# Last pass of a routed expert layer: half of the row gathers land in a free region and VectorE adds them

### What does this kernel compute?

```
x = x + tanh(g_xattn) * xattn(layernorm(x))
x = x + tanh(g_ffn) * ffn(layernorm(x))

def ffn(x):                       # 2048 tokens x 512
    scores = sigmoid(gate_w @ x) + gate_b
    weights, indices = top_k(scores, 4)
    weights = weights / weights.sum(-1)
    shared = silu(x @ w1_shared) * (x @ w3_shared) @ w2_shared
    h = silu((x @ w1[e]) * (x @ w3[e]))            # for each expert e, hidden size 352
    routed = sum over the 4 chosen e of weight[e] * (h @ w2[e])
    return shared + routed
```

### What does the change do?

In the last pass (k = 3) only token tiles 0 to 7 are gathered with an add, as before. For tiles 8 to 15 POOL issues plain gathers into `landing`, a new name for the region of `xt_hi` and `xt_lo`, one eighth of it for each tile. These eight gathers have semaphores of their own (`row_landed`) and no wait in front. Behind its last tile step DVE waits for `row_landed[i]` and for the third pass of tile 8+i, adds `landing[:, i, :]` to `acc_tile(8+i)` and counts `row_added`. SP stores tiles 8 to 15, each behind its add; ACT's queue stores tiles 0 to 7.

```diff
+        row_landed = [sem(f"s_row_landed{i}") for i in range(TT // 2)]
+        s["row_added"] = sem("s_row_added")
+        landing = sb("landing", [P, TT // 2, D], F32, at=shifted_at)
...
-            for t in range(1, TT, 2):
-                sp.wait_ge(tile_gathered[t], 16 * TOPK)
+            for t in range(TT // 2, TT):
+                sp.wait_ge(s["row_added"], t - TT // 2 + 1)
                 sp.dma_start(out_rows[t], acc_tile(t)).then_inc(s["out_stored"], 16)
...
-            for k in range(1, TOPK):
+            for k in range(1, TOPK - 1):
                 add_rows(k)
+            add_rows(TOPK - 1, range(TT // 2))
+            for i in range(TT // 2):
+                j = (TT // 2 + i) * TOPK + TOPK - 1
+                g.indirect_dma_start(
+                    out=landing[:, i, :], out_offset=None, in_=expert_out,
+                    in_offset=bass.IndirectOffsetOnAxis(ap=out_row[:, j:j + 1], axis=0)).then_inc(
+                        row_landed[i], 16)
...
-            for t in range(0, TT, 2):
+            for t in range(TT // 2):
                 act.wait_ge(tile_gathered[t], 16 * TOPK)
                 act.dma_start(out_rows[t], acc_tile(t)).then_inc(s["out_stored"], 16)
...
+            for i in range(TT // 2):
+                t = TT // 2 + i
+                dve.wait_ge(row_landed[i], 16)
+                dve.wait_ge(tile_gathered[t], 16 * (TOPK - 1))
+                v.tensor_tensor(acc_tile(t), acc_tile(t), landing[:, i, :], ALU.add).then_inc(
+                    s["row_added"], 1)
```

More of the change, by code:

```diff
@@ L663, in _, with add_rows @@
             refill(NE - 1, 1, load_routed(NE - 1))
-            def add_rows(k):
+            def add_rows(k, tiles=range(TT)):
                 for parity in range(2):
@@ L674, in add_rows @@
                     wait_alone()
-                for t in range(TT):
+                for t in tiles:
                     j = t * TOPK + k
```

### Where does the old version spend its time?

The page is one execution under the profiler, slowest core; times in us unless marked ns, Lnnn a source line. Parts: engine busy times, 40 slices in busy tenths (PEclk is TensorE's granted clock), DMA queues, the critical chain, the costliest instruction groups (busy, mean ns, idle before and its releaser), DMA issues.

```text
span 891.4 us, 16696 instructions
## 1 busy us (share of the span) xinstructions
PE 776.3 (87%) x4484; PEld 691.3 (78%) x4485; DVE 449.3 (50%) x901; ACT 301.4 (34%) x586; POOL 526.2 (59%) x377
## 2 busy tenths in 40 slices
PE   4558479987797979999999999998899999899992
PEld 3435367766585869999999999997799999789991
DVE  5998688879866543333433343332233333233331
ACT  1537247266433222322332332332232332223220
POOL 1323567485756881240786751776870487878882
PEclk9787779999889999999999999998899999989997
DMA  8355483497123434252465454464553368869999
GB/s 304 104 187 199 154 314 136 169 376 269 62 91 138 177 116 145 74 173 86 141 199 180 148 151 134 148 193 127 163 181 104 116 201 186 179 138 218 220 202 284
DMA packets 68857, 153.53 MB, mean 172 GB/s; under 512 B 6720, under 2 KB 8768, under 8 KB 68832
## 3 DMA queue, kind: packets, MB, share of 16 engines
q0 software_dynamic: 24400, 70.86, 30.2%
q1 hardware_dynamic: 32768, 59.03, 19.5%
q10 hardware_dynamic: 11664, 23.33, 7.2%
HBM read 85.43 MB, written 67.76 MB: 172 GB/s over the span
## 4 chain that ended last, share of the span: by engine, by line
PE 49%; POOL 20%; DVE 15%; issue 6%; ACT 4%; DMA 2%; ACTq 2%; POOLq 1%; SPq 0%; DVEq 0%
PE bank L710 25%; PE bank L727 12%; POOL acc L679 10%; POOL ring_lo L500 4%; PE bank L1150 3%; PE bank L823 2%; PE bank L718 2%; PE bank L735 2%; POOL dispatched L556 2%; ACTq L1309 2%; POOL ring_hi L498 2%; DVE amax L1636 1%; PE bank L841 1%; POOL ring_lo L515 1%; ACT wa L1243 1%
## 5 line engine op out<-in xcount | busy, mean ns | idle before, releaser
L710 PE MATMUL bank<-ring_hi,xr_hi 128*128 x632 | 163.0, 339 | 14.5 <-DVE xr_lo L2082 14.5
L710 PE MATMUL bank<-ring_lo,xr_hi 128*128 x632 | 155.2, 327 | 0.0
L710 PE MATMUL bank<-ring_hi,xr_lo 128*128 x632 | 155.0, 327 | 0.0
L498 POOL CAST ring_hi<-raw 128x1408 fp32r<-128x1408 f32 x34 | 47.0, 1383 | 161.6 <-PE bank L710 146.1
L710 PEld LDWEIGHTS bank<-ring_hi,xr_hi 128*128 128x128 f32 x632 | 110.5, 192 | 22.7 <-issue 16.4
L1206 ACT ACTIVATE ht_hi<-bank 128x384 fp32r<-128x384 f32 x95 | 46.6, 491 | 233.8 <-PE bank L718 229.8
L2091 DVE TENSOR_TENSOR ht_lo<-bank,ht_hi 128x384 fp32r<-128x384 f32 x79 | 44.1, 558 | 154.8 <-ACT ht_hi L1206 154.7
L727 PE MATMUL bank<-ring_hi,ht_hi 112*128 (+3 forms) x285 | 114.8, 403 | 4.0 <-ACT spare L1301 2.7
L679 POOL DMA_INDIRECT acc<-expert_out,out_row x64 | 99.1, 1549 | 23.3 <-issue 23.3
L710 PEld LDWEIGHTS bank<-ring_hi,xr_lo 128*128 128x128 f32 x632 | 112.9, 191 | 0.0
L710 PEld LDWEIGHTS bank<-ring_lo,xr_hi 128*128 128x128 f32 x632 | 112.7, 191 | 0.0
(11 more groups left out here) (229 smaller groups left out, 1278.2 us busy)
## 6 DMA issues: line engine op xcount, KB each, us to landing
raw<-in_L_ffn_w_routed_dram POOLq DMA_DIRECT2D x32, 704.0 KB, 4.8
x_in<-dispatched SPq DMA_DIRECT2D x79, 264.0 KB, 2.9
expert_out<-zero_rows ACTq DMA_DIRECT2D x9, 2304.0 KB, 17.2
expert_out<-y_out SPq DMA_DIRECT2D x79, 256.0 KB, 2.0
raw<-in_L_ffn_w_routed_dram POOLq DMA_DIRECT2D x16, 448.0 KB, 4.2
dispatched<-zero_rows SPq DMA_DIRECT2D x1, 4224.0 KB, 29.8
acc<-in_x_dram SPq DMA_DIRECT2D x4, 1024.0 KB, 11.4
raw<-in_L_ffn_w_routed_dram POOLq DMA_DIRECT2D x16, 256.0 KB, 4.1
```

The lines of the kernel that those rows point to most:

```text
L498: g.tensor_copy(hi, raw13[:, :, m, :]).then_inc(s[rounded], 1)
L710: last = mm(outs[m], half[:, c * P:(c + 1) * P], ring13(w, slot_at, c, m), start=(c == 0 and half is x_hi and w is ring13_hi), stop=(c == ...
```

### How fast was the old version?

| | us |
|---|---|
| three runs, median | 901.99 |
| three runs, each | 893.54, 901.99, 902.14 |
| the profiled execution | 893.16 |
| its span (first to last recorded event) | 891.4 |

### Did it help?

The kernel now needs 0.75% less time.

| | before | with the change |
|---|---|---|
| median | 900.09 us (893.54 to 902.15) | 889.96 us (887.18 to 897.68) |
| profiled execution, span | 893.16, 891.4 | 894.8, 893.1 |

The ratio of the changed kernel to the one before is 0.9925, 95% interval 0.9898 to 0.9953, over 13 executions of each: some 6.7 us faster, between 4 and 9. (The quotient of the two medians is lower, 0.9887; the ratio with its interval is used here.) The profiled execution of the changed kernel, though, is longer than that of before. This is the first thing to read right: its tile loop ended later, and the tail behind it is shorter. I call tail the time from the end of DVE's last scaling of an expert tile to the end of the span. Before it is 891.4 - 876.2 = 15.2 us.

The account below looks back on a forecast made before the run. It took PE to bound the tile loop and DMA transfers the tail. Stores queued behind 878.8 add 8 x 0.70 and 1.3, landing at 885.7 instead of 890.9; 901.99 - 5.2 = 896.8 us, range 886 to 901.

Parts of the forecast that it names:

- the two heights: Whole execution times: executions lie at two levels 8.6 us apart, two at each, and nothing in the trace parts them.
- The add in the transfer costs POOL 0.57 us a gather: POOL's eight last gathers: without the add 0.97 us instead of 1.54, starting 1.28 apart instead of 1.85.
- A plain gather costs the engines 0.70 us instead of 1.58: DMA engines, last eight gathers: priced like plain scatters, saving 7.0 us of engine time in all.
- the transfer is hidden anyway: Rival, DMA engines: a plain gather costs the same 1.58 us, the backlog stays; 902.4 us on the median; chance 0.08.
- At 872 the engines are free or nearly so: DMA engines before ACT's first output store: 9.3 us of work in 10, so no gather backlog is left.
- Eight adds, 5.2 to 5.8 us, covered by the queue of the engines: DVE behind its loop: adds end at 881.4 to 882.0, while the DMA engines' queue sets the end at 885.7.
- The 1.25 us of SP's stores is a wait for room: SP's output stores in the tail: slow because the queue is full; the same store takes 0.36 us inside the loop.
- SP's issue is a price of its own: Rival, SP's output stores: starts stay 1.34 us apart, last landing 888.4, a gain of 2.5 us; chance 0.22.
- The backlog is gone sooner: Rival, tail: stores drain faster than 0.70 us and adds overlap, DVE is last, a gain of 7.4 us; chance 0.09.
- The adds are locked out by POOL: Rival, DVE's adds: each takes 3.37 us beside POOL's work on the same memory, 14 us slower; chance 0.03.
- moving stores between the queues brings nothing of itself: ACT's and SP's output stores: all share 16 DMA engines, so the split into halves leaves the last landing at 885.7.

Follow-up runs that it names:

- Experiment 4: The change with the add kept in its eight gathers into the landing region, zeroed at the tile loop's start; tail 16.3 us, ratio to before 0.9965.
- experiment 2: The change's eight plain gathers and DVE's adds, but stores split as before, even tiles on ACT's queue, odd on SP; tail 11.2 us, ratio to before 0.9941.
- experiment 3: The change without DVE's eight adds, so the fourth expert's share is missing in tiles 8 to 15; tail 11.8 us, ratio to before 0.9958.
- experiment 1: The kernel before with only its output stores split by halves, all gathers still adding; tail 16.2 us, ratio to before 0.9981.
- experiment 7: All sixteen last-pass gathers plain, adds in loop gaps, POOL storing tiles 0 to 9 behind its last gather; tail 8.7 us, ratio to before 0.9900.
- experiment 8: As experiment 7, but POOL issues a store behind each of the gathers 10 to 15; tail 7.7 us, ratio to before 0.9894.
- experiment 6: The change with all sixteen last-pass gathers plain and DVE's adds in gaps of the loop's last steps; tail 10.9 us, ratio to before 0.9926.
- experiment 9: The kernel of experiment 7 run again; tail 8.1 us, ratio to before 0.9921.

### Why was the prediction right or wrong?

The forecast of 896.8 came from a gain of 5.2 us on the median, a ratio of 0.994; measured were 0.9925 and, in a second comparison, 0.9943. The time itself, 889.96, lies 7 us under the forecast because the median of the changed kernel fell to the lower of the two heights, which the range had been drawn to hold. That is luck: eight of the 13 executions with the change fell there and three of the 13 before, and no run ties this to the change, whose two profiles have an early and a late end of the loop. That the ratio came out as forecast is in part luck too, for in the tail, where the gain lies, it is smaller than 5.2 us. Step by step:

- *The add in the transfer costs POOL 0.57 us a gather.* Right: 0.95 us and 1.26 apart, where 0.97 and 1.28 were taken from the scatters. Experiment 4, with 1.54 us for a gather with add into the same region, shows that it is the add and not the direction.
- *A plain gather costs the engines 0.70 us instead of 1.58.* Nearly: 0.76 to 0.83. The case that the transfer is hidden anyway falls with it.
- *At 872 the engines are free or nearly so.* This is the step that failed in size. The gathers landed after 3.8 to 5.2 us, not 2.8, the last at 880.0, so 2.7 us behind ACT's first store, where 1.9 was worked out; yet the forecast's sum put nothing for them behind that store. From ACT's first store to the last landing I worked out 885.7 - 871.8 = 13.9 us: 18 stores (16 output tiles, two expert tiles) at 0.70 and 1.3 for the landing. Measured are 892.6 - 877.3 = 15.3. The DMA queues over these 15.3 us (SP's, ACT's and POOL's), and POOL's in the kernel before, over the 19.1 us from 871.8 to 890.9:

```profile
q1 hardware_dynamic: 1440, 2.62, 45.8%
q10 hardware_dynamic: 1152, 2.10, 36.4%
q0 software_dynamic: 124, 0.38, 8.1%
...
q0 software_dynamic: 668, 1.20, 35.3%
```

  The stores took 0.822 x 15.3 = 12.6 us of the engines, as forecast; the gathers still took 0.081 x 15.3 = 1.2 us, nearly all of what was missing, and 1.8 in the second profile. Before it was 0.353 x 19.1 = 6.7 us. In the tail, which was to be 886.2 - 876.2 = 10.0, that gives 11.4, and 11.8 in the second profile: 3.4 to 3.8 us less than the one profile of before, and by the mean over the four profiles with eight plain gathers (11.5: the change twice, experiments 2 and 3) against the three with adding ones (15.9) 4.4.
- *Eight adds, 5.2 to 5.8 us, covered by the queue of the engines.* Right: 0.68 us each, 4.90 in all, and without them (experiment 3) the tail is no shorter.
- *The 1.25 us of SP's stores is a wait for room.* It is at least no fixed price: with the change SP hands over its first store in 0.33 us, four of the next in 0.9 to 1.2 and the last three in 0.64. So the case in which SP's issue is a price of its own falls. That the DMA engines are full is not enough to slow a store: their share is 1.00 when SP issues that first one, and 1.01 in the stretch in which its stores to `expert_out` take 0.36 us. The wait for room fits these rows, but no row shows the queue itself.
- *The backlog is gone sooner* did not come about: DVE is not last.
- *The adds are locked out by POOL* did not come about either: POOL had issued its last gather 5 us before the first add.

That moving stores between the queues brings nothing of itself was weighed with a rule of the Trainium skill ("DMA: Bandwidth & Descriptors", "Issuing engines are not separate DMA queues"); experiments 1 and 2 agree with it, at 16.2 against 15.2 us and 11.2 against 11.4. In experiments 7 and 8 a store moved to another engine's program did shorten the tail, because that engine comes to it earlier.

### What carries over to other kernels?

An indirect gather that adds on its way can cost twice a plain one on the DMA engines (1.58 us against about 0.8 here) and half as much again on POOL (1.85 us from one to the next against 1.26), so where the DMA engines are full and VectorE is not, land the rows beside the target and add them there. Then look at what is left: here it was not the time in which an engine hands over a store that counted but the moment at which the first one could be issued, and that is set by which engine's program it stands in. To judge a gain of a few microseconds at the end of a kernel, measure from the last event that the change cannot touch, not over the whole time.

### What did the runs show of the hardware that I had not expected?

The tile loop, the same in all these kernels but for its last three steps in experiments 6 to 9, ended anywhere between 874.5 and 884.9 us. The difference is there from the loop's start on. The stretch of 315 to 345 us in the profile of before and of the change:

```profile
315.00:345.00 30.00, 26.12 (x156) 23.79 (x154) 12.96 (x23) 8.50 (x16) 20.18 (x12) 1.00 0.47 146
```

```profile
315.00:345.00 30.00, 23.14 (x120) 21.04 (x121) 14.85 (x18) 6.98 (x14) 19.98 (x13) 0.89 0.43 128
```

In the second the loop had begun 2.3 us later (SP's first load at 317.3 instead of 315.0), and TensorE was granted a mean of 0.89, that is for a part of the stretch 1.2 GHz instead of 2.4: 120 matrix products instead of 156. The clock is not all of it, for the profile of experiment 9 has 155 products at 0.94. DVE's and POOL's timelines show more. Behind its first low rows DVE works out the row numbers of the gathers (`shifted`, then `out_row`), while POOL splits the next weights (`ring_lo`); before, then with the change:

```profile
320.02 1.34 DVE L2114 TENSOR_TENSOR shifted<-onehot_all,row_base 128x1024 f32<-128x1024 f32 x1
...
320.36 4.08 POOL L500 TENSOR_TENSOR ring_lo<-raw,ring_hi 128x1408 fp32r<-128x1408 f32 x1
```

```profile
322.29 3.79 DVE L2124 TENSOR_TENSOR shifted<-onehot_all,row_base 128x1024 f32<-128x1024 f32 x1
...
327.89 3.19 DVE L2129 CAST out_row<-out_row_f 128x64 uint32<-128x64 f32 x1
...
321.82 3.17 POOL L503 TENSOR_TENSOR ring_lo<-raw,ring_hi 128x1408 fp32r<-128x1408 f32 x1
...
327.85 3.18 POOL L503 TENSOR_TENSOR ring_lo<-raw,ring_hi 128x1408 fp32r<-128x1408 f32 x1
```

Before, DVE's operation begins first and takes 1.34 us, and the conversion to `out_row` 0.20. With the change POOL's begins first, and DVE's two take 3.79 and 3.19 us beside POOL's, as in the earlier trace rows; the second low rows, which PE needs for the next tile, come at 331.0 instead of 325.2. That is about the whole lead of 5.5 us with which the kernel before came to its tail. All eleven profiles fall in two groups: where DVE begins first (1.2 to 1.5 us) the loop ends between 874.5 and 876.9, where POOL does (3.8 to 4.2 us) between 879.9 and 884.9. The change has one profile in each, so it does not decide this. The two heights of the times, of which the prediction says that nothing in the trace parts them, would follow from this order; the executions without a profile cannot be checked. What decides which engine comes first in an execution stays open, and no run forces the order.

And VectorE's adds with two SBUF inputs, which had been slowed by a POOL operation on the same memory, were not slowed by POOL's issuing of indirect DMAs: in experiment 7 three of them beside such an issue took 1.88 us (0.63 each), where eight alone took 4.90 (0.61 each); POOL's issue took 1.15 us there instead of 0.95.
